# A three-stage transformer layer on one core: Pool's fills, P's low halves, expert weight rows, the router and the turned slots rearranged

## The chip, the cores and the metric

One NeuronCore of a Trainium2 chip runs the whole program. The metric is the time of one execution on the device in microseconds; less is better. TensorE is PE in the profile, VectorE is DVE, ScalarE is ACT, GpSimd (called Pool here) is POOL, SyncE is SP.

## The reference, cut to what matters

`x` is 512 tokens of 512 numbers, `ctx` 8192 rows of 512. Three layers follow each other, each on a layer norm of `x` and added back to it.

```python
# 1: slot attention, three iterations, with a GRU as the update
Pn = rmsnorm(P, input_norm_w); k = Pn @ Wk.T; v = Pn @ Wv.T
for _ in range(3):
    q = rmsnorm(slots, slot_norm_w) @ Wq.T
    attn = softmax(q @ k.T * scale, axis=-2)
    attn = attn / (attn.sum(-1, keepdims=True) + EPS)
    slots = gru_cell(attn @ v, slots, gru_wi, gru_wh, gru_bi, gru_bh)
# 2: causal attention, 16 heads of 32, rotary q and k with an rms norm
out = softmax(mask(rms(rope(q)) @ rms(rope(k)).T / sqrt(32))) @ v @ w_out.T
# 3: 6 experts of width 256, the best 2 of them per token
q = tanh(x @ proj_w.T / 0.3); logits = -(6 - q @ anchors.T) / 2 / temp
w = softmax over the two largest logits, 0 elsewhere
out = sum_e w[e] * (gelu(x @ w1[e]) @ w2[e])
```

## The kernel before, in words

All engines run their own instruction streams, written out by hand, and meet through semaphores; what stands first in an engine's stream runs first. Nearly all products are made of three fp16 ones: each operand is a high half plus a low half (`split_low` and its kin make the low one), and `PARTS3` says which are multiplied.

**The slots.** Slots lie transposed in `h32` (512 features in 4 chunks `c` of 128 partitions, 512 slots along the columns). Each iteration streams the 64 tiles of the context. At its end `slot_sums` adds up the attention weights on TensorE, VectorE puts their reciprocals on four diagonals (`spread`, L1013, tile `diag`), TensorE broadcasts them, and the updates are scaled. Then four gates `a` = 0 to 3, one per chunk: TensorE makes six products each (`unit_part`, units u0 to u0+5), of 12 instructions, the first three from the old slots `hs`, the last three from the updates `qu`. VectorE and ScalarE take turns over one gate: tanh of r (L739), first step (L1151), second (L1154), third, which adds unit u0+4 (L1160), tanh of n (L747), difference (L1165), tanh of z (L751), and the last two steps (L1168, L1170), which write `h32` and count `h_new`. TensorE waits for `h_new` of gate a-2 ahead of gate a.

In the last iteration VectorE also makes `tail_tables`, in the middle of which it waits for Pool's `power` (count `aw_pow`). Pool makes its fills for the heads as soon as the last tile is used: `ka[96:128]` (L542, 32 partitions x 8192 columns), ones in `v_high` (L544), zeros in `junk` (L545); then that `power`.

**Turning back, and the layer norm.** TensorE turns `h32` with 16 transposes into banks 4 to 7, all of them behind the last gate's products, the last chunk's four behind the last `h_new`. Then it works through 12 filler products (`busy`) and the turns of the normed tiles. `layer_norm_by_tile` on VectorE does per tile of 128 tokens: add the slots to `x1` (L1182), statistics (L908), their mean and variance (L909), add epsilon (L910). Pool makes the power, VectorE the normed tile (L903) one tile later and the low half (L881) two tiles later. ScalarE makes the high half (L763).

**Query, key and value.** Twelve products `qkv(n)`: n = 0 to 3 query tiles, 4 to 7 key tiles, 8 to 11 value tiles. Eight rounds of rotary and norm over VectorE, ScalarE and Pool follow (Pool: L560, L567, L574), and `turn_qk` and `keep_qk` (L1215 on VectorE) bring the heads' rows into `qa` and `ka`.

**The heads.** Each head h has scores twice. `s_product` (four pieces k, banks 4 to 6) gives VectorE the row maxima (L1238, four reductions), from which `set_m` makes two fp16 halves (L1244, L1245). `turn_m` turns them on TensorE (L1628), `keep_m` on ScalarE (L810) copies the 32 x 512 result into rows 96 to 127 of `qa`. `st_product` then makes the transposed scores with the maximum already taken off, in two groups g of 512 and 768 columns (`P_SPAN`). ScalarE takes the exponential twice per group, in fp32 (L818) and as the fp16 high half `p_hi` (L821). VectorE subtracts for the low half `p_lo` (`low_p`, L1254). `pv` multiplies with the values. `normal` divides two heads by their sums (L1260, L1263), `att_halves` (ScalarE, L825) and `att_rest` (VectorE, L1268) split four heads, SyncE turns them by DMA, and `attention_out(g)` multiplies with the output weights. TensorE's order in head h: `st_product(h)`, `turn_m(h+1)`, `s_product(h+2)` k = 0 to 2, `pv(h-1)`, `s_product(h+2, 3)`. Behind the heads: `attention_out(0)` once `normal(6)` is done, `pv(15)`, and the other three.

**The experts.** A second layer norm by tile, with fillers of 3, 5, 5, 5 and 5 products about TensorE's turns. `keep_xn` (L839) keeps an fp32 copy of each turned tile for the router, `hidden(q)` are the twelve first products, `expert_out(q)` the second ones. The router is 16 fp32 products of 6 columns behind `hidden(0)`; a chain of 18 small VectorE instructions follows, to `w_set`. The six weights per token are turned, and `weight_rows(e)` spreads row e over 128 partitions with an fp32 product for `weigh` (L1345).

The rows that the change names, as they stand before:

```python
            pool.wait_ge(acc_done, 1 + ITERS * (NT + 1))
            pool.memset(ka[96:P], S_MAX).then_inc(tail_set, 1)
            pool.wait_ge(tail_set, 1)
            pool.memset(v_high[:, :, :, HD:HD + 1], 1.0).then_inc(tail_set, 1)
            pool.memset(junk[:, :], 0.0).then_inc(tail_set, 1)
            pool.wait_ge(tail_set, 3)
            pool.wait_ge(aw_step, 2)
            power(aw[:, 65:66], aw[:, 66:67], 1, aw_pow)
```

## Time and profile before

| | us |
|---|---|
| median of three runs | 1542.4 (1540.48 to 1543.84) |
| the profiled execution | 1542.82 |
| its span in the trace | 1541.0 |
| granted TensorE clock, mean | 0.991 |

| engine | busy us | share of the span |
|---|---|---|
| TensorE products | 1490.5 | 97% |
| VectorE | 888.2 | 58% |
| ScalarE | 604.3 | 39% |
| Pool | 116.6 | 8% |

Times below are microseconds from the span's start, unless marked ns. A line of the timeline gives start, length, engine, line of the kernel, operation, what is written from what, and how many instructions are merged in it; in brackets the idle time before it and what ended that. The last tile of the third iteration ends near 1244, the heads run from about 1367 to 1437, the experts from 1463 to the end.

### The profile page before, as it was taken

What the parts mean: (1) busy time and instruction counts of PE and PEld (TensorE: products, weight loads), DVE (VectorE), ACT (ScalarE), POOL (GpSimd) and SP (SyncE); (2) the same over time, 40 slices, a digit from 0 to 9 for tenths busy, and PEclk for the clock granted to TensorE, in tenths of its full rate; (3) what the DMA queues carried; (4) which work ended last, traced back from release to release, by engine and by line L of the source; (5) the groups of instructions that cost most, each with busy time, mean ns of one, the idle gap of its engine ahead of it and who ended that gap; (6) DMA issues with size and microseconds to landing.
All of it is one profiled execution on the core that took longest, in us unless ns stands there. A gap on an engine that the chain in (4) does not pass through costs nothing. (4 is left out here: it accounts for less than half of the span.)

```text
span 1541.0 us, 23829 instructions
## 1 busy us (share of the span) xinstructions
PE 1490.5 (97%) x7400; PEld 689.3 (45%) x7400; DVE 888.2 (58%) x1888; ACT 604.3 (39%) x1145; POOL 116.6 (8%) x226
## 2 busy tenths in 40 slices
PE   9999999999999999999999999999999989887799
PEld 5444444444444444444444444444444434455343
DVE  2478777777535555455555266666655562769632
ACT  1854554444222444443332134444433211479421
POOL 0111111111000000000000000000000020430000
PEclk9999999999999999999999999999999999989999
DMA  8266666555334332321121323333321212000000
GB/s 315 80 183 185 193 184 172 155 148 151 109 97 103 96 109 95 109 82 54 48 85 46 101 76 96 104 101 102 102 80 50 82 41 76 1 1 11 19 1 28
DMA packets 150319, 149.12 MB, mean 97 GB/s; under 512 B 87680, under 2 KB 87936, under 8 KB 150272
## 3 DMA queue, kind: packets, MB, share of 16 engines
q1 hardware_dynamic: 150000, 147.46, 32.8%
q0 software_dynamic: 272, 1.05, 0.2%
q8 instruction: 27, 0.44, 0.1%
q14 instruction: 20, 0.16, 0.0%
HBM read 105.48 MB, written 25.17 MB: 85 GB/s over the span
## 5 line engine op out<-in xcount | busy, mean ns | idle before, releaser
L1361 PE MATMUL banks<-qu,pt 128*128 128x512 f16 x2304 | 529.4, 379 | 5.9 <-DVE qu L1034 3.4
L1361 PE MATMUL banks<-ah,pn 128*128 128x512 f16 x2304 | 528.8, 379 | 2.5 <-DVE ah L1063 2.3
L1361 PEld LDWEIGHTS banks<-qu,pt 128*128 128x128 f16 x2304 | 224.6, 98 | 280.3 <-DVE ea L1043 5.4
L1361 PEld LDWEIGHTS banks<-ah,pn 128*128 (+1 forms) x2304 | 223.2, 98 | 280.2 <-issue 14.9
L670 ACT ACTIVATE ea<-banks,st 128x512 f32<-128x512 f32 x192 | 149.2, 777 | 506.8 <-DVE st L1053 506.8
L1063 DVE SCALAR_TENSOR_TENSOR ah<-ea,st,ah 128x512 f16<-128x512 f32 x192 | 144.4, 752 | 151.6 <-ACT ah L675 151.6
L1051 DVE TENSOR_REDUCE st<-banks 128x1 f32<-128x512 f32 x192 | 132.6, 691 | 109.4 <-PE banks L1361 109.4
L1361 PE MATMUL banks<-pn 128*128 128x512 f16 (+1 forms) x608 | 166.6, 432 | 4.4 <-DVE pn L1263 3.3
L675 ACT ACTIVATE ah<-ea,st 128x512 f16<-128x512 f32 x192 | 138.5, 722 | 81.7 <-DVE st L1061 81.7
L1066 DVE SCALAR_TENSOR_TENSOR acc<-ea,st,acc 128x512 f32<-128x512 f32 x192 | 143.3, 746 | 0.0
L1361 PE MATMUL banks<-hs,wr 128*128 128x512 f16 x576 | 130.9, 383 | 0.2
L1361 PEld LDWEIGHTS banks<-pn 128*128 128x128 f16 (+1 forms) x608 | 70.8, 119 | 93.7 <-issue 36.7
L1361 PE MATMUL banks<-qu,wr 128*128 128x512 f16 x432 | 95.8, 379 | 0.4 <-ACT qu L590 0.4
L1361 PEld LDWEIGHTS banks<-hs,wr 128*128 128x128 f16 x576 | 56.8, 99 | 71.7 <-issue 8.3
L1059 DVE RECIPROCAL st<-st 128x1 f32<-128x1 f32 x192 | 31.0, 162 | 89.5 <-ACT ea L670 86.3
L482 POOL TENSOR_TENSOR st<-st 128x1 f32<-128x1 f32 (+1 forms) x78 | 45.8, 587 | 381.9 <-DVE st L1027 177.1
L1361 PEld LDWEIGHTS banks<-qu,wr 128*128 128x128 f16 x432 | 42.0, 98 | 52.2 <-ACT qu L590 1.3
L1151 DVE TENSOR_SCALAR ea<-banks,st,gb 128x512 f32<-128x512 f32 x12 | 9.7, 810 | 84.2 <-ACT ea L739 84.2
L881 DVE SCALAR_TENSOR_TENSOR pn<-cx,st,pn 128x512 f32 (+1 forms) x64 | 48.1, 752 | 8.8 <-DVE pn L1021 0.9
L739 ACT ACTIVATE ea<-banks,gb,st 128x512 f32<-128x512 f32 x12 | 9.3, 779 | 92.7 <-PE banks L1361 92.7
L1053 DVE TENSOR_SCALAR st<-st 128x1 f32<-128x1 f32 x192 | 41.0, 214 | 6.8
L499 POOL TENSOR_TENSOR st<-st 128x1 f32<-128x1 f32 x64 | 19.7, 307 | 283.4 <-ACT junk L666 283.4
(222 smaller groups left out, 1056.0 us busy)
## 6 DMA issues: line engine op xcount, KB each, us to landing
pt<-pt_scratch SPq DMA_DIRECT2D x128, 256.0 KB, 2.6
wr<-weight_units SPq DMA_DIRECT2D x84, 256.0 KB, 2.6
cx<-in_ctx SPq DMA_DIRECT2D x64, 256.0 KB, 2.9
pt_scratch<-pt SPq DMA_DIRECT2D x64, 256.0 KB, 2.9
weight_units<-wr SPq DMA_DIRECT2D x28, 256.0 KB, 3.0
cx<-in_wqkv_t SPq DMA_DIRECT2D x24, 256.0 KB, 2.8
cx<-in_w_t SPq DMA_DIRECT2D x24, 256.0 KB, 2.7
cx<-in_w SPq DMA_DIRECT2D x24, 256.0 KB, 2.7
```

The source lines that it names most:

```text
L482: pool.tensor_tensor(dst, src, st[:, 0:1].to_broadcast([P, n]), ALU.pow).then_inc(done, 1)
L499: pool.tensor_tensor(st[:, 44 + j:45 + j], st[:, 40 + j:41 + j], st[:, 1:2], ALU.add).then_inc(cx_ms, 1)
L670: act.activation(ea[:, j % 2], SC[j % 2][:, :], ACT.Exp, bias=st[:, 80 + j % 2:81 + j % 2], scale=st[:, 25:26], accum_out=st[:, 84 + j % 2 ...
L675: act.activation(ah[:, j % 2, 0], ea[:, j % 2], ACT.Copy, scale=st[:, 92 + j % 2:93 + j % 2]).then_inc(attn_high, 1)
L881: dve.scalar_tensor_tensor(dst, src, scale, high, ALU.mult, ALU.subtract).then_inc(done, 1)
L1051: dve.reduce_max(st[:, 88 + b:89 + b], SC[b][:, :], AX.X).then_inc(soft_step, 1)
L1053: dve.tensor_scalar(st[:, 80 + b:81 + b], st[:, 88 + b:89 + b], st[:, 28:29], None, ALU.mult)\
L1059: dve.reciprocal(st[:, 90 + b:91 + b], st[:, 84 + b:85 + b]).then_inc(soft_step, 1)
L1063: dve.scalar_tensor_tensor(ah[:, b, 1], ea[:, b], st[:, 92 + b:93 + b], ah[:, b, 0], ALU.mult, ALU.subtract)\
L1066: dve.scalar_tensor_tensor(acc[:, :], ea[:, b], st[:, 92 + b:93 + b], acc[:, :], ALU.mult, ALU.add)\
L1151: dve.tensor_scalar(ea[:, 2], A[2][:, :], st[:, 27:28], gb[:, 8 + a:9 + a], ALU.mult, ALU.add).then_inc(gate_step, 1)
L1361: return pe.matmul(o, w, r, start=start, stop=stop, **kw)
```

## The change

Six things are done.

1. Pool first waits for `aw_step` and makes its `power`, then fills; `ka`'s upper rows in four pieces of four heads.
2. The larger group (768 columns) of every low half `p_lo` is made by Pool, the smaller (512) stays with VectorE; two semaphores take the place of one. `keep_m` goes from ScalarE to VectorE. `normal(6)` goes from the end of head 15 to head 14. The low halves of v are made two and two behind the first two heads' maxima. The last value product is issued in two parts, the second behind the first scores.
3. The expert weights are split into three fp16 terms (18 rows in place of 6), turned in fp16, copied, and spread with one fp16 product per expert; the scale goes into `weigh`.
4. The router's products for tile i-1 stand behind the turn of tile i, those of the last behind `hidden(0)`; fillers are 3, 5, 2 and 2 products.
5. Three chunks of the slots are turned ahead of the last gate's units u0+3 to u0+5. VectorE adds those 384 columns to `x1` and takes their statistics between the second and third step of the last gate, and the last 128 columns afterwards.
6. The picker matrix is made for 18 rows with one reduction more.

```diff
-            pool.memset(ka[96:P], S_MAX).then_inc(tail_set, 1)
-            pool.wait_ge(tail_set, 1)
+            pool.wait_ge(aw_step, 2)
+            power(aw[:, 65:66], aw[:, 66:67], 1, aw_pow)
+            pool.wait_ge(aw_pow, 1)
+            for n in range(4):
+                pool.memset(ka[96:P, 4 * n:4 * n + 4], S_MAX).then_inc(tail_set, 1)
+            pool.wait_ge(tail_set, 4)
...
+            def low_p(h):
+                a, b = P_SPAN[1]
+                pool.wait_ge(e_set, 2 * h + 2)
+                pool.wait_ge(p_high, 2 * h + 2)
+                if h >= 2:
+                    pool.wait_ge(pv_mm, h - 1)
+                pool.tensor_tensor(p_lo[h % 2][:, a:b], e32[h % 2][:, a:b], p_hi[h % 2][:, a:b], ALU.subtract).then_inc(p_low_rest, 1)
+
+            for h in range(H):
+                low_p(h)
...
-                    act.wait_ge(p_low, 2 * (h - 1))
+                    act.wait_ge((p_low_first, p_low_rest)[g], h - 1)
...
-                if h + 1 < H:
-                    keep_m(h + 1)
                 exps(h, 1)
...
+                    if a == C - 1 and final:
+                        dve.wait_ge(x1_in, 16)
+                        for i in range(TT):
+                            dve.wait_ge(back_turned, i + 1)
+                            post(dve.tensor_tensor(x1[:, i, 0:D - P], x1[:, i, 0:D - P], ps[4 + i][:, 0:D - P], ALU.add))
+                        dve.wait_ge(vec, count[0])
+                        for i in range(TT):
+                            post(dve.bn_stats(slot_stats[:, i, 0], x1[:, i, 0:D - P]))
                     dve.wait_ge(unit_used, unit + 5)
...
+            def slot_tile_stats(i):
+                dve.wait_ge(back_turned, TT + i + 1)
+                step(dve.tensor_tensor(x1[:, i, D - P:D], x1[:, i, D - P:D], ps[4 + i][:, D - P:D], ALU.add))
+                step(dve.bn_stats(slot_stats[:, i, 1], x1[:, i, D - P:D]))
+                step(dve.bn_aggr(st[:, 120 + 2 * i:122 + 2 * i], slot_stats[:, i]))
...
                     for k in range(4):
                         s_maximum(h, k)
                     set_m(h)
-                if h == 0:
-                    for i in range(TT):
-                        low_v(i)
+                for i in range(2 * h, 2 * h + 2):
+                    low_v(i)
+                if h == 0:
+                    keep_m(0)
             for h in range(H):
-                low_p(h, 0)
+                if h + 1 < H:
+                    keep_m(h + 1)
+                low_p(h)
                 if h + 2 < H:
                     for k in range(4):
                         s_maximum(h + 2, k)
                     set_m(h + 2)
-                low_p(h, 1)
-                if h >= 3 and h % 2 == 1:
+                if 3 <= h < H - 1 and h % 2 == 1:
                     normal((h - 3) // 2)
+                if h == H - 2:
+                    normal(H // 2 - 2)
...
+            step(dve.scalar_tensor_tensor(wt, ex..., S_R, top..., ALU.mult, ALU.mult))
+            step(dve.tensor_copy(w3[:, :, 0:NE], wt))
+            step(dve.tensor_tensor(w_rest, wt, w3[:, :, 0:NE], ALU.subtract))
+            step(dve.tensor_copy(w3[:, :, NE:2 * NE], w_rest))
+            dve.tensor_tensor(w3[:, :, 2 * NE:W3], w_rest, w3[:, :, NE:2 * NE], ALU.subtract).then_inc(w_set, 1)
             dve.wait_ge(w_turned, 1)
-            dve.tensor_scalar(rb[0:NE, :], ps[6][0:NE, :], st[0:NE, 5:6], None, ALU.mult).then_inc(wT_kept, 1)
+            dve.tensor_copy(rb16, ps[6][0:W3, :].bitcast(F16)[:, 0:K]).then_inc(wT_kept, 1)
...
                     unit_part(u0 + 2, B[2], hs, True, True)
+                    if it == ITERS - 1 and a == C - 1:
+                        pe.wait_ge(h_new, C * ITERS - 1)
+                        for i in range(TT):
+                            for c in range(C - 1):
+                                ins = turn(ps[4 + i][:, c * P:(c + 1) * P], h32[:, c, i * P:(i + 1) * P])
+                            ins.then_inc(back_turned, 1)
                     unit_part(u0 + 3, B[0], qu, False, True, ready=updates_ready if a == 0 else None)
...
+            qkv(3 * TT - 1, range(C // 2))
...
             for k in range(4):
                 s_product(0, k)
+            qkv(3 * TT - 1, range(C // 2, C))
             turn_m(0)
...
             for i in range(TT):
-                busy(5 if i else 3, ps[7])
+                busy((3, 5, 2, 2)[i], ps[7])
                 turn_xn(1, i)
-            busy(5, ps[6])
+                if i >= 1:
+                    router(i - 1)
...
-                mm(ps[6 + e % 2][:, :], pick[:, e], rb[0:NE, :]).then_inc(wb_mm, 1)
+                mm(ps[6 + e % 2][:, :], pick[:, e], rb16).then_inc(wb_mm, 1)
```

## Rows read from the trace of the kernel before

**Rows 1.** Windows: busy us of each engine, granted clock, DMA share, in heads and experts

```profile
1390.00:1400.00 10.00, 8.03 (x144) 5.67 (x144) 9.79 (x26) 9.85 (x14) 0.00 (x0) 1.00 0.01 2
...
1500.00:1510.00 10.00, 10.00 (x45) 4.21 (x44) 2.67 (x4) 2.41 (x4) 0.00 (x0) 1.00 0.00 0
```

**Rows 2.** Timeline, from the slot sums to gate 1: second iteration, then third

```profile
830.73 0.95 PE L1361 MATMUL banks<-ones,acc 128*128 128x1 f32 x8
...
832.12 0.88 DVE L1013 TENSOR_SCALAR diag<-sm,st 128x128 f32<-128x128 f32 x4
...
846.18 7.93 PE L1361 MATMUL banks<-hs,wr 128*128 128x512 f16 x36
...
1244.31 0.95 PE L1361 MATMUL banks<-ones,acc 128*128 128x1 f32 x8
1244.55 6.92 POOL L542 MEMSET pn<- 32x8192 f16 x1 [102.39 <-PE banks L1361]
...
1245.71 6.79 DVE L1013 TENSOR_SCALAR diag<-sm,st 128x128 f32<-128x128 f32 x4
...
1267.98 7.93 PE L1361 MATMUL banks<-hs,wr 128*128 128x512 f16 x36
```

**Rows 3.** Timeline, last gate, turned slots, layer norm, first query product

```profile
1312.29 0.75 DVE L1160 SCALAR_TENSOR_TENSOR ea<-banks,st,ea 128x512 f32<-128x512 f32 x1 [0.24 <-PE banks L1361]
...
1314.60 1.48 PE L1364 MATMUL banks<-sm,h 128*128 128x128 f32 x12
...
1324.44 2.76 PE L1361 MATMUL banks<-pn 128*128 128x512 f16 x12
```

**Rows 4.** Windows (columns as in rows 1), behind the `diag` copies

```profile
1252.00:1256.00 4.00, 3.45 (x6) 1.25 (x7) 1.80 (x5) 0.00 (x0) 0.35 (x1) 0.50 0.00 0
```

**Rows 5.** Timeline of the heads: last exponentials of head 0, 15; one head; a turn

```profile
1369.28 0.40 PE L1628 MATMUL banks<-hf,junk 128*32 128x128 f16 x4 [1.76 <-DVE junk L1245]
...
1375.83 0.98 ACT L821 ACTIVATE h<-banks,aw 128x768 f16<-128x768 f32 x1
...
1403.37 1.68 DVE L1238 TENSOR_REDUCE aw<-banks 128x1 f32<-128x512 f32 x4
...
1405.40 0.96 DVE L1254 TENSOR_TENSOR ea<-qu,h 128x768 f16<-128x768 f32 x1
1406.28 0.20 DVE L1260 RECIPROCAL aw<-banks 128x8 f32<-128x8 f32 x1
...
1406.92 0.68 DVE L1268 TENSOR_TENSOR pn<-pn 128x512 f16<-128x512 f32 x1
1407.52 0.68 DVE L1254 TENSOR_TENSOR h<-pn,h 128x512 f16<-128x512 f32 x1
...
1435.90 1.01 ACT L821 ACTIVATE h<-banks,aw 128x768 f16<-128x768 f32 x1
```

**Rows 6.** Timeline of the rotary stage: VectorE's copy, Pool's subtraction

```profile
1341.56 0.68 DVE L1215 COPY cx<-banks 96x1024 f16<-96x1024 f16 x1
...
1342.95 1.15 POOL L574 TENSOR_TENSOR ea<-wr,ea 128x512 f16<-128x512 f32 x1
```

**Rows 7.** Timeline of the second iteration: Pool's sums beside VectorE

```profile
614.31 0.19 POOL L523 TENSOR_TENSOR aw<-aw 128x1 f32<-128x1 f32 x1 [4.99 <-ACT junk L656]
...
619.51 0.74 DVE L1066 SCALAR_TENSOR_TENSOR acc<-ea,st,acc 128x512 f32<-128x512 f32 x1
619.58 0.73 POOL L523 TENSOR_TENSOR aw<-aw 128x1 f32<-128x1 f32 x1 [5.08 <-ACT junk L656]
```

**Rows 8.** Timeline, end of the attention

```profile
1438.65 4.69 PE L1361 MATMUL banks<-pn 128*128 128x512 f16 x12 [3.35 <-DVE pn L1263]
...
1444.12 0.21 DVE L1260 RECIPROCAL aw<-banks 128x8 f32<-128x8 f32 x1 [4.93 <-PE banks L1361]
```

**Rows 9.** Groups by form, PE, from 1438: busy us, mean ns

```profile
L1361 PE MATMUL banks<-rb,ea 6*128 6x512 f32 x12 | 6.5, 631 | 0.0
...
L1361 PE MATMUL banks<-pj,pn 128*128 128x6 f32 x32 | 3.6, 251 | 0.0
```

More of the change, by code:

```diff
@@ L280, in slot_kernel @@
         qm = junk[:, :].rearrange("p (s i d) -> p s i d", s=4, i=TT)
+        slot_stats = diag[:, 0, 0:2 * TT * 6].rearrange("p (i k s) -> p i k s", i=TT, k=2)
+        rb16 = rb[0:W3, 0:K // 2].bitcast(F16)
+        w3 = acc[:, 0:TT * W3 // 2].bitcast(F16).rearrange("p (t e) -> p t e", t=TT)
         tab = rb[:, :].rearrange("p (w t d) -> p w t d", w=4, t=TT)
@@ L845, in _ @@
             keep_xn(TT - 1)
-            act.wait_ge(z_mm, 1)
-            act.activation(rope_t[:, 0, 0:TT * NE], ps[3][:, 0:TT * NE], ACT.Tanh, scale=1 / QUANT_TEMP).then_inc(router_exps, 1)
+            act.wait_ge(z_mm, TT)
+            act.activation(rope_t[:, 0, 0:TT * NE], ps[6][:, 0:TT * NE], ACT.Tanh, scale=1 / QUANT_TEMP).then_inc(router_exps, 1)
             def gelu(q):
@@ L898, in layer_norm, with layer_norm_by_tile @@
                                       ALU.subtract, ALU.mult).then_inc(done, 1)
-            def layer_norm_by_tile(src, dst, powers, done, make, follow):
+            def layer_norm_by_tile(src, dst, powers, done, tile_stats, follow):
                 def norm(i):
@@ L1176, in _ @@
             iterations(dve, iteration)
-            dve.wait_ge(x1_in, 16)
-            def add_slots(i):
-                dve.wait_ge(back_turned, i + 1)
-                step(dve.tensor_tensor(x1[:, i], x1[:, i], ps[4 + i][:, :], ALU.add))
+            def slot_tile_stats(i):
[3 more added lines that the diff above has]
+                step(dve.bn_aggr(st[:, 120 + 2 * i:122 + 2 * i], slot_stats[:, i]))
             def low_x(n, i):
@@ L1246, in set_m, with keep_m, low_p @@
                     .then_inc(m_set, 1)
[L1248 to L1251 removed]
+            def keep_m(h):
+                dve.wait_ge(m_turned, h + 1)
+                dve.tensor_copy(qa_rows(h, slice(96, P)), S_BANK[2][96:P, :].bitcast(F16)[:, K:2 * K]).then_inc(m_kept, 1)
+            def low_p(h):
+                a, b = P_SPAN[0]
+                dve.wait_ge(e_set, 2 * h + 1)
+                dve.wait_ge(p_high, 2 * h + 1)
                 if h >= 2:
                     dve.wait_ge(pv_mm, h - 1)
[L1254 removed]
+                dve.tensor_tensor(p_lo[h % 2][:, a:b], e32[h % 2][:, a:b], p_hi[h % 2][:, a:b], ALU.subtract).then_inc(p_low_first, 1)
             def normal(pair):
@@ L1554, in _ @@
             iterations(pe, iteration)
-            pe.wait_ge(h_new, C * ITERS - 1)
-            for c in range(C):
-                if c == C - 1:
-                    pe.wait_ge(h_new, C * ITERS)
-                for i in range(TT):
-                    ins = turn(ps[4 + i][:, c * P:(c + 1) * P], h32[:, c, i * P:(i + 1) * P])
-                    if c == C - 1:
-                        ins.then_inc(back_turned, 1)
+            pe.wait_ge(h_new, C * ITERS)
+            for i in range(TT):
+                turn(ps[4 + i][:, (C - 1) * P:D], h32[:, C - 1, i * P:(i + 1) * P]).then_inc(back_turned, 1)
             def turn_xn(n, i):
@@ L1570, in turn_xn, with qkv @@
                 ins.then_inc(xn_turned, 1)
-            def qkv(n):
+            def qkv(n, chunks=range(C)):
                 w, i = n // TT, n % TT
@@ L1578, in qkv @@
                     pe.wait_ge(xh_low, i + 1)
-                for c in range(C):
+                for c in chunks:
                     for pi, (a, b) in enumerate(PARTS3):
@@ L1602, in _ @@
             turn_xn(0, 3)
-            for n in range(1, 3 * TT):
+            for n in range(1, 3 * TT - 1):
                 qkv(n)
-                if n >= 3 and n - 3 < 2 * TT:
+                if n >= 3:
                     turn_qk(n - 3)
+            qkv(3 * TT - 1, range(C // 2))
             pe.wait_ge(qk_kept, 2 * TT)
@@ L1690, in _, with router @@
                 attention_out(g)
+            def router(i):
+                pe.wait_ge(x32_set, i + 1)
+                for c in range(C):
+                    ins = mm(ps[6][:, i * NE:(i + 1) * NE], xnT[:, c, i * P:(i + 1) * P], pj[:, c * NE:(c + 1) * NE], c == 0, c == C - 1)
+                ins.then_inc(z_mm, 1)
             for i in range(TT):
-                busy(5 if i else 3, ps[7])
+                busy((3, 5, 2, 2)[i], ps[7])
                 turn_xn(1, i)
-            busy(5, ps[6])
+                if i >= 1:
+                    router(i - 1)
             def hidden(q):
@@ L1720, in _ @@
             hidden(0)
-            pe.wait_ge(x32_set, TT)
-            for i in range(TT):
-                for c in range(C):
-                    ins = mm(ps[3][:, i * NE:(i + 1) * NE], xnT[:, c, i * P:(i + 1) * P], pj[:, c * NE:(c + 1) * NE], c == 0, c == C - 1)
-            ins.then_inc(z_mm, 1)
+            router(TT - 1)
             hidden(1)
```

62 lines of the change are left out of this document (30 added, 32 removed).

## The prediction, made before the change was run

> **What bounds the kernel now.** I read the page first. TensorE is busy nearly all the time, so I asked where it isn't: the windows of ten microseconds over the tail [rows 1]. There the reader should see two kinds of stretch. In the heads of the attention VectorE and ScalarE are both almost full and TensorE has gaps. In the expert layer TensorE is full and the others have time, so anything taken from TensorE there shortens the kernel. Next I took the last end of the slot loop, where VectorE's `diag` copies stand out, and laid the third iteration beside the second, which runs the same code [rows 2]. Then I followed the gates' end and the layer norm by the timeline [rows 3], the clock by a window [rows 4], the heads by the starts on VectorE and ScalarE [rows 5], and the end of the attention by the chain of waits, read as a timeline [rows 8]. The streaming over the context, 1240 us of the span, isn't touched.
>
> **Pool fills moved.** Now Pool fills ka's upper rows as soon as the last tile is used, one instruction of 6.92 us. VectorE's four `diag` copies, ready then, take 6.79 us, where the same four take 0.88 us one iteration earlier, and TensorE's broadcast waits for them. From the slot sums to the first product of gate 1 the second iteration needs 846.18 - 830.73 = 15.45 us, the third 1267.98 - 1244.31 = 23.67 us [rows 2]. The difference, 8.2 us, holds the wait and the half clock that follows it [rows 4]. The change lets Pool first do the power that `tail_tables` waits for, then fill in four pieces of 1.73 us, during the gates. There VectorE may meet one piece, at most 1.7 us, in gate 0. TensorE waits for gate 0's result only ahead of gate 2, two stretches like the 7.93 us one of [rows 2] later, so this is hidden. The fills must only end before the heads, 100 us on. I take the whole -8.2; bounds -8.2 and -6.5.
>
> The Trainium skill ("SBUF — State Buffer", Who interferes with whom) says that a VectorE copy in a two-port mode and a GpSimd instruction exclude each other for the whole instruction, the one that came second waiting. The trace agrees for this pair: 6.79 us under the fill, 0.88 us without. By that rule too the gain would be 8.2 us.
>
> **Slots turned in two parts.** Twelve of the sixteen transposes go ahead of the last three gate products, and eight VectorE instructions go between the second and third step of the last gate. TensorE: 12 transposes, 1.48 us busy, some 1.35 net, ahead of work that VectorE waits for [rows 3]. VectorE: four adds and four statistics over 384 of 512 columns. Over 512 such an instruction lasts 0.68, and the next can start 0.60 behind it (as the low half at 1407.52 does, [rows 5]); 384 columns then take 0.55, and the next starts after 0.47. I price the statistics like the adds: 8 x 0.47 and a wait in the middle, 3.9 us. Is there a gap to hide it? The step behind it, L1160, had waited only 0.24 us for TensorE. The second step ends at 1312.05 now, so the third would start at 1312.05 + 1.35 + 3.9 = 1317.3 instead of 1312.29: 5.0 later. One microsecond is won back, as ScalarE's tanh of z, which was what the fourth step waited for, is no longer so. The last slots come 3.9 us later. In return each of four tiles has add and statistics over 128 columns (0.29 each) instead of 512: 4 x 0.8 = 3.2 us. Alone this gives +0.7; the wait of the turned tiles behind the first query product makes it about +1.1.
> But TensorE now stands idle from about 1315.7 to 1321.0, 5.3 us. Behind the wait for the `diag` copies the granted clock was 0.50 [rows 4], the lower of the two levels, and behind one of 3.35 us twelve 512-column products took 4.7 us instead of 12 x 0.22 [rows 1, 8]. Ahead of the first turn of xn stand twelve such filler products. At half rate, started at 1321.8, they end near 1326.5. Then come the first turn (0.4), the high half (0.6), the low half (0.7) and their hand-overs, and the first query product moves from 1324.44 to 1328.3: +3.9 [rows 3]. This is what I take; bounds +1.1 (clock kept) and +4.5. The rope stage behind it runs on Pool's pace and gives nothing back.
>
> **Heads.** A head now costs (1435.90 - 1375.83)/15 = 4.0 us [rows 5]. Both engines are near it. ScalarE loses `keep_m` and is then no longer near it. VectorE loses the larger low half (0.88 start to start), and gets `keep_m`: 32 partitions x 512 columns of fp16 from PSUM. The nearest row is a COPY of 1024 such columns at 0.68 us [rows 6]; nothing is under 0.20 [rows 5]. Half the columns over a floor of 0.15 give 0.42, 0.38 to the next start. The new thing is that `keep_m` stands in VectorE's own order directly behind `set_m`, with TensorE's turn between: 0.05 + 0.40 + 0.03 = 0.48 us in which VectorE stands. Its loop: 0.38 + low half 0.60 + maxima and `set_m` 2.03, 2.10 to the end of the last, + 0.48 = 3.56. `normal` (1406.28 to 1406.92, 0.64) fills that gap every second head and adds 0.16; `att_rest` (to 1407.52, 0.60) comes every fourth. Mean 3.56 + 0.08 + 0.15 = 3.79, that is 0.21 less than now, 14 times: -3.0. The start: the split of the last value product lets the first scores go 1.2 us sooner (their inputs were kept, TensorE was still multiplying). The order on VectorE, with two low halves of v behind the second head's maxima, spends this again. The last heads have no maxima any more, and there ScalarE's lost `keep_m` and the earlier `normal` count: -1.7. Together -4.7.
> Against it: the larger low half on Pool. A Pool subtraction of this kind over 512 columns takes 1.15 us [rows 6], so 768 take 1.73. It has to be done before `pv`, about 2.8 us after the exponentials, and that fits into 3.8. What it meets on VectorE is open. A Pool add of 0.19 us elsewhere took 0.73 where it began 0.07 us into a VectorE instruction with two SBUF inputs [rows 7]. VectorE has two such a head, the low half and the second step of `set_m`, and a Pool pass begins at about the end of each head's exponentials, where VectorE is in its maxima; it reaches into `set_m` by some 0.3 us in half of the heads or so. I take +0.1 a head, +1.5 in all; bounds 0 and 1.73 a head. Heads: -3.2.
>
> The same section of the Trainium skill says that a VectorE instruction with two SBUF inputs and a GpSimd instruction that reads SBUF exclude each other. The trace agrees in one direction [rows 7]; that VectorE waits for Pool's reads no row shows. By that rule the waits above are certain wherever the two meet, without it the heads would give -4.7.
>
> **End of the attention.** Now 7.2 us pass from the last exponential (1435.90 + 1.01) to `normal(7)` at 1444.12 [rows 5, 8]: low half, `normal(6)`, `attention_out(0)` at half clock, `pv(15)`. Afterwards `normal(6)` is done in head 14, and `attention_out(0)` runs while ScalarE does head 15. The chain is Pool's pass 1.78, `pv(15)` 0.8: 2.6 us. -4.6; if the clock falls there all the same, the twelve products end 2.3 late, so bounds -2.3 and -4.6.
>
> **Router.** Four tiles of 3.6/4 = 0.9 us [rows 9]; three go from behind `hidden(0)` to between the turns. Each waits for a copy of the turned tile that ScalarE makes behind the next high half, so the last turns and `hidden(0)` itself come later, about as much as is saved. I take 0; bounds -2.7 and +2.7 (less filler, hence a colder clock).
>
> **Weight rows.** Six fp32 products are 12 passes of 6.5 us on the full engine [rows 9]. In fp16 each is one pass at 10.0/45 = 0.22 [rows 1]: 1.3. -5.2. Four more steps of VectorE, 0.85 us, come before `w_set`; TensorE has two hidden products, over 5 us, to cover 5.5. The scale in `weigh` has idle cover.
>
> **Sum.** -8.2 + 3.9 - 3.2 - 4.6 + 0 - 5.2 = -17.3. The profiled execution took 1542.82 (span 1541.0): 1525.5. The median shown is 0.4 below it: 1525.1, say 1525.
>
> **Rivals.** (1) The clock holds through the slots' gap: +1.1 for +3.9, 1522. For it: the gap's end is near the length at which the clock fell. Chance 0.2. (2) Pool and VectorE shut each other out often enough to eat the heads' gain: 1528. For it [rows 7]. 0.15. (3) The clock falls among the router's narrow products or before `attention_out(0)`: +2.5, 1527.5 to 1530. 0.15. (4) The far side: Pool's pass lies in the way of VectorE's low half in every head. Each costs 1.73, the loop 5.5, 14 x 1.5 = +21 for -3.2: 1549, slower. It decides from 1.2 us a head. Against it: Pool begins with the last exponential, the low half of the next head is ready two exponentials after that. 0.03. (5) The fills do not give their gain, because what VectorE waits for isn't the fill: 1533. The second iteration speaks against it. 0.03. The forecast, 1522.5 to 1527: 0.44.
>
> The range 1517 to 1532 takes (1) to (3), also two of them together, and a `keep_m` at either end. Under 0.2%, 3 us, a change can't be told: faster 0.96, same 0.01, slower 0.03.
>
> **What would show it.** `diag` copies all near 0.28 us and gate 1 of the third iteration 15.5 us after the sums; the last slots about 4 us later against the gate products and a granted clock of 0.5 behind; a period of 3.7 to 3.9 a head, VectorE waiting about 0.5 us for L1628's turn; 2.6 us from the last exponential to `normal(7)`; no weight row over 0.4 us. Wrong, if Pool's pass is much over 1.73 or low halves on VectorE wait over 1 us.

## The result, and the profile after

| | before | after |
|---|---|---|
| median us | 1542.56 (4 runs, 1540.48 to 1543.84) | 1533.26 (4 runs, 1532.01 to 1534.18) |
| profiled execution, its span | 1542.82, 1541.0 | 1532.01, 1530.2 |

Ratio 0.9939, 95% interval 0.9924 to 0.9954: 9.3 us faster, where 17.5 were forecast, and outside the range. Laid stretch by stretch over the trace of before:

| stretch | before | after | difference | forecast |
|---|---|---|---|---|
| slot sums to gate 1 | 23.67 | 15.46 | -8.2 | -8.2 |
| gate 1 to the first rotary reduction | 61.63 | 64.63 | +3.0 | +3.9 |
| from there to the last exponential's end (heads) | 107.30 | 107.73 | +0.4 | -3.2 |
| to `normal(7)` | 7.21 | 2.86 | -4.35 | -4.6 |
| first add of attention to `hidden(0)` | 12.86 | 17.89 | +5.0 | 0, with the next line |
| `hidden(0)` to the turned weights | 12.96 | 10.94 | -2.0 | |
| from there to the end | 64.96 | 60.56 | -4.4 | -5.2 |

The 1244 us ahead of the slot sums differ by up to 2 us between profiles of kernels that don't touch them (1243.75 to 1245.80), so below the stretches carry more than the medians. The 6.1 us between `normal(7)` and the first add are the same in both and left out of the table. Two terms failed: the heads and the router.

Windows of after (columns as in [rows 1], which its first two answer to; the third answers to [rows 4]; the fourth is the start of the heads; the last is the router among the turns):

```profile
1390.00:1400.00 10.00, 7.68 (x143) 5.85 (x144) 8.63 (x23) 8.74 (x12) 3.61 (x3) 1.00 0.01 2
...
1500.00:1510.00 10.00, 10.00 (x47) 4.37 (x46) 2.52 (x4) 2.41 (x4) 0.00 (x0) 1.00 0.01 2
...
1252.00:1256.00 4.00, 3.79 (x18) 1.43 (x16) 3.29 (x10) 1.41 (x2) 1.50 (x2) 1.00 0.29 88
1368.00:1376.00 8.00, 7.27 (x63) 4.62 (x62) 5.31 (x11) 6.42 (x8) 2.35 (x2) 0.50 0.00 0
...
1452.00:1462.00 10.00, 8.63 (x30) 5.62 (x31) 2.07 (x7) 1.83 (x4) 0.00 (x0) 0.50 0.00 0
```

The experts are as full as they were. In the heads VectorE and ScalarE have more than one microsecond in ten free now, and still the heads aren't shorter: what was freed there went into waits. And the router's ten microseconds run on the lower clock.

Timeline of after, the parts that answer to [rows 2, 3, 8]:

```profile
1244.04 0.95 PE L1397 MATMUL banks<-ones,acc 128*128 128x1 f32 x8
...
1245.43 0.88 DVE L1023 TENSOR_SCALAR diag<-sm,st 128x128 f32<-128x128 f32 x4
...
1255.05 1.86 DVE L1001 TENSOR_SCALAR aw<-aw 128x32 f32<-128x32 f32 x1 [0.51 <-POOL aw L489]
...
1304.91 1.95 DVE L1173 TENSOR_TENSOR pn<-pn,banks 128x384 f32<-128x384 f32 x4
1306.89 1.94 DVE L1176 BATCH_NORM_STATS2 diag<-pn 128x6 f32<-128x384 f32 x4
1308.75 0.73 DVE L1178 SCALAR_TENSOR_TENSOR ea<-banks,st,ea 128x512 f32<-128x512 f32 x1
...
1312.48 1.11 PE L1400 MATMUL banks<-sm,h 128*128 128x128 f32 x4 [4.88 <-DVE h L1188]
1313.38 3.83 PE L1397 MATMUL banks<-pn,hf 128*128 128x512 f16 x12
...
1430.86 2.75 PE L1397 MATMUL banks<-pn 128*128 128x512 f16 x12
...
1431.99 1.64 POOL L600 TENSOR_TENSOR ea<-qu,h 128x768 f16<-128x768 f32 x1 [1.98 <-issue]
```

The reader should see the four `diag` copies at 0.88 us; the one VectorE instruction that met a piece of the fill, 1.86 us, hidden; eight instructions for the slots, 3.9 us ahead of the third step (L1178); TensorE's 4.88 us of idle time behind them and the twelve fillers at 3.83 us; and at the end `attention_out(0)`, 2.75 us long, which begins with the last exponential and ends together with Pool's last pass, behind which `pv(15)` follows.

Timeline of after, one head on VectorE, with Pool's pass (answers to [rows 5]):

```profile
1390.63 0.43 DVE L1269 COPY cx<-banks 32x512 f16<-32x512 f16 x1 [0.49 <-PE banks L1667]
1391.09 0.69 DVE L1277 TENSOR_TENSOR ea<-qu,h 128x512 f16<-128x512 f32 x1
1391.81 1.68 DVE L1257 TENSOR_REDUCE aw<-banks 128x1 f32<-128x512 f32 x4
1391.93 1.64 POOL L600 TENSOR_TENSOR ea<-qu,h 128x768 f16<-128x768 f32 x1 [2.14 <-issue]
1393.53 0.18 DVE L1263 TENSOR_SCALAR junk<-aw 128x4 f16<-128x4 f32 x1
1393.74 0.18 DVE L1264 SCALAR_TENSOR_TENSOR junk<-aw,junk 128x4 f16<-128x4 f32 x1
...
1394.58 0.43 DVE L1269 COPY cx<-banks 32x512 f16<-32x512 f16 x1
```

`keep_m` (L1269) waits 0.49 us for the turn, as forecast (0.48). But from `keep_m` to the low half it takes 0.46 us, forecast 0.38, and from the low half to the maxima 0.72, forecast 0.60: nothing overlaps there. Pool's pass lies beside the maxima, which read PSUM, and ends at 1393.57, just as `set_m` (L1263, L1264) begins.

Timeline of after, the router on TensorE:

```profile
1450.42 0.60 PE L1400 MATMUL banks<-sm,pn 128*128 128x128 f32 x4
1452.19 1.88 PE L1397 MATMUL banks<-pj,pn 128*128 128x6 f32 x8 [1.18 <-ACT pn L851]
1453.92 1.01 PE L1397 MATMUL banks<-pn,hf 128*128 128x512 f16 x2
1454.73 1.06 PE L1400 MATMUL banks<-sm,pn 128*128 128x128 f32 x4
1456.97 1.88 PE L1397 MATMUL banks<-pj,pn 128*128 128x6 f32 x8 [1.18 <-ACT pn L851]
1458.70 4.52 PE L1397 MATMUL banks<-pn 128*128 128x512 f16 x12
```

Each of the three tiles between the turns waits 1.18 us for `keep_xn` (L851), and the turn of the next tile (L1400) stands behind it.

### The profile page after: what moved, and what is told of

It reads as the page before. It is cut to its first block, busy times and chain, and to the rows that moved or that the text cites. A ratio compares the mean times of both kernels' runs of the same rounds, so it can differ in the third digit from the quotient of the medians.

```text
span 1530.2 us, 23821 instructions
## 1 busy us (share of the span) xinstructions
PE 1482.5 (97%) x7383; PEld 688.9 (45%) x7383; DVE 881.8 (58%) x1901; ACT 594.3 (39%) x1129; POOL 144.7 (9%) x245
## 4 chain that ended last, share of the span: by engine, by line
PE 84%; DVE 8%; ACT 3%; issue 2%; POOL 1%; DMA 0%; DVEq 0%; ACTq 0%; POOLq 0%
PE banks L1397 82%; DVE aw L1257 1%; PE banks L1631 1%; ACT qu L609 0%; POOL ea L583 0%; DVE ea L1053 0%; DVE ea L1142 0%; PE banks L1400 0%; ACT ea L645 0%; ACT ea L639 0%; DVE rb L1025 0%; ACT pn L633 0%; DVE h L1277 0%; DVE hs L893 0%; DVE qu L1139 0%
```

## The experiments

A "stretch" is one of the table above. Every time of an experiment is a median of 4 runs or more, its ratio is to the kernel before.

**Router back behind hidden(0).**

```diff
-                busy((3, 5, 2, 2)[i], ps[7])
+                busy(5 if i else 3, ps[7])
                 turn_xn(1, i)
-                if i >= 1:
-                    router(i - 1)
+            busy(5, ps[6])
...
             hidden(0)
-            router(TT - 1)
+            for i in range(TT):
+                router(i)
```

> The changed kernel with the router's four tiles behind hidden(0) and fillers of 3, 5, 5, 5 and 5 again. Theory: putting the router between the turns is what lengthens the stretch from normal(7) to the turned expert weights (34.9 us after the change, 31.9 before it), because TensorE waits there for ScalarE's copies in its own order and with few fillers falls to half clock. Then this kernel has about 31 us there (31.9 less the part that the fp16 weights save) and its span is 2.5 to 4 us shorter than 1530.2. Rival: the 3 us come from the four more VectorE steps ahead of w_set; then the stretch stays at 34 us or more and the time does not change.

1531.08 us, 0.9921 (0.9905 to 0.9938). To `hidden(0)` 12.87 us, as before; but from there to the turned weights 14.70, where before took 12.96. Two stretches together 27.57 against 28.83: the order costs 1.3 us net. From `normal(7)` to the turned weights it takes 33.7 us, between the 31 of the theory and the 34 of the rival. A window shows why not less:

```profile
1458.00:1466.00 8.00, 8.00 (x35) 4.88 (x35) 3.65 (x15) 1.27 (x3) 0.00 (x0) 0.59 0.00 0
```

The 32 narrow products run in one piece from 1456.9 to 1461.3. The granted clock fell at 1459.5, with TensorE busy all the time, and stayed low for 6.8 us; in the kernel before it was low for 3.4 us, directly behind the same piece.

**Slots in one part.** The transposes, adds and statistics as they stood before; all else stays.

> The changed kernel with all sixteen transposes, adds and statistics of the slots behind the last gate again. Theory: eight VectorE instructions on the last gate's chain and the half clock behind TensorE's idle time cost 3.0 us from gate 1 to the first rotary reduction (64.6 us after the change, 61.6 before). Then 61.6 us here, span about 1527.2. Rival: the part is free and the 3 us are due to the moved fills; then 64.6 stays.

1530.23 us, 0.9919 (0.9902 to 0.9935). Gate 1 to the rotary stage is 61.63 us again, exactly that of before, and the twelve fillers take 2.75 us: this part of the change costs 3.0 us, the fillers' low clock with it, as expected. In other profiles with the same slot code the fillers take up to 4.48 us and the stretch 64.6 to 65.3, so the cost is 3.0 to 3.7.

**Slots in two parts, one step earlier.** The twelve transposes stand ahead of unit u0+2, VectorE's eight instructions ahead of the gate's first step, which has TensorE's products to wait for.

> The changed kernel with the first part of the turned slots moved again: TensorE's twelve transposes between units u0+1 and u0+2 of the last gate, VectorE's four adds and four statistics at the head of the last gate, where VectorE otherwise waits 10 us for the tanh of r. Theory: the part is good and only its place was wrong. Then the last slots come 1.3 us later than with everything behind (the transposes), not 3.9, TensorE's idle time is short, the clock stays at full speed, and from gate 1 to the first rotary reduction pass 60 to 61.5 us instead of 64.6: span about 1526. Rival: the transposes and the finer tiles eat it: 63 us or more.

1530.24 us, 0.9917 (0.99 to 0.9933). The last `h_new` comes 50.43 us behind gate 1 (49.12 before, 52.92 after), but from there to the rotary stage it still takes 11.79 us: 62.22 in all, 0.6 worse than undivided and between theory and rival. VectorE's share is hidden; the smaller tiles behind it win only 0.7 us (11.79 for 12.51). What leads to the first query product there are TensorE's idle gap and the cold fillers (3.89 us for twelve); that they are the reason was read from the trace and not tried.

**keep_m back on ScalarE, Pool's pass stays.**

> The changed kernel with keep_m on ScalarE; the larger low half stays on Pool. Two readings of why VectorE's instructions no longer overlap in the heads (the maxima start 0.72 us behind the start of the low half, before the change 0.60). (A) keep_m reads and writes partitions 96 to 127, and an instruction that changes the partitions from those of the one ahead starts only when that one is done: then the distance is 0.60 again. (B) It is Pool's pass beside VectorE: then it stays 0.72. Time: ScalarE is the bound again with 3.85 us a head and 0.13 for att_halves, so a period near 3.9 to 4.0 and the span within 2 us of 1530.2 either way.

1539.93 us, 0.9988 (0.9978 to 0.9999), 6.7 slower than the change. The first reading held (from low half to maxima 0.60 us or so again), the time did not: 4.33 us a head. Pool's pass now falls on `set_m`:

```profile
1393.34 0.18 DVE L1270 TENSOR_SCALAR junk<-aw 128x4 f16<-128x4 f32 x1
1393.38 1.64 POOL L600 TENSOR_TENSOR ea<-qu,h 128x768 f16<-128x768 f32 x1 [2.21 <-ACT h L840]
1393.56 1.50 DVE L1271 SCALAR_TENSOR_TENSOR junk<-aw,junk 128x4 f16<-128x4 f32 x1
```

Four columns, two SBUF inputs, 1.50 us instead of 0.18, ending with Pool's pass. So VectorE does wait for Pool's reads, which [rows 7] showed only the other way round. Six instructions of `set_m` stand so in this profile, 6.9 us in all, and each ends with Pool's pass: about as much as the time that the kernel lost.

**The larger low half back on VectorE, keep_m stays there.**

> The changed kernel with the larger low half back on VectorE, keep_m staying there: what the Pool pass is worth alone. Theory (VectorE's order is the bound of the heads): its loop of 3.78 and 3.95 grows by the 0.88 us of that instruction, less the part of keep_m's wait of 0.49 that it covers and the stalls against Pool, so 4.6 to 4.8 a head and some 9 us on the kernel, 1541 to 1543. Rival (Pool's pass and VectorE shut each other out for nearly as much as it takes off): less than 4.3 a head, 1536 or less.

1539.98 us, 0.9984 (0.9974 to 0.9993). 4.43 us a head and 6.7 us slower than the change: both between theory and rival. Pool's pass is gone here, so this loss has another cause than the one above: VectorE has both the wait for the turn and the 0.88 us of the larger low half. How much is the clock's isn't known: the lower level covers 19 us of these heads, against 12 after.

**Both back.**

> The changed kernel with both edits of the head loop undone (keep_m on ScalarE, the larger low half on VectorE); the early normal(6), the split value product and all else stay. Theory (the two edits together are worth nothing or a little less than nothing: 0.21 us a head of cover won, the same lost to held and locked instructions): the mean from head to head is 4.0, the two low halves of the last head bring 0.5 to 1 us more behind the last exponential, and the time is 1532.5 to 1534. Rival (the edits do save something that a longer start hides): the mean is 4.1 or more, time 1535 and over.

1532.64 us, 0.9941 (0.9924 to 0.9958): the same time as with both edits, as expected. From the start of the first to the end of the last exponential 63.18 us, after 63.56. The four together:

| `keep_m` on | larger low half on | median us | first to last exponential, us |
|---|---|---|---|
| ScalarE | VectorE | 1532.64 | 63.18 |
| ScalarE | Pool | 1539.93 | 69.01 |
| VectorE | VectorE | 1539.98 | 69.65 |
| VectorE | Pool | 1533.26 | 63.56 |

Each edit alone costs about 7 us, the second one gives them back. For Pool's pass the rows of after above say how: with `keep_m` and its wait ahead of the maxima, `set_m` begins at 1393.53 and Pool's pass ends at 1393.57; without them it falls into the pass. And with `keep_m` and its wait on VectorE the larger low half has to go, since VectorE needs 4.43 us a head for both. The totals hide that the low clock fell differently: 5 us of it in the heads with both back, 12 after, and 1.1 us more lost in the router's stretch with both back. From the first rotary reduction to `normal(7)` it takes 109.85 us with both back and 110.1 to 110.6 with both edits.

**low_p ahead of keep_m.**

```diff
             for h in range(H):
+                low_p(h)
                 if h + 1 < H:
                     keep_m(h + 1)
-                low_p(h)
```

> The changed kernel with one swap in VectorE's order of the heads: low_p(h) first, keep_m(h+1) behind it. Theory (the round trip set_m, turn on TensorE, keep_m is what stands on VectorE): low_p covers the 0.49 us for which keep_m waits now, and heads without normal take 0.46 + 0.72 + 1.72 + 0.39 = 3.3 us on VectorE, those with it stay at 3.95, so the mean of 4.02 falls to 3.75 to 3.85 and the kernel ends 2.5 to 4 us earlier, near 1529.5 to 1530.5. Rival (the ring through ScalarE or Pool sets the period, and VectorE only waits elsewhere): keep_m's wait vanishes, another one of the same size stands at low_p or at the maxima, and the time is 1533.

1532.9 us, 0.9938 (0.9921 to 0.9955): no change to be measured, as the rival said. The wait of `keep_m` is gone, and pairs of heads without `att_rest` take 3.5 and 4.1 us instead of 3.78 and 3.95; part of it came back elsewhere:

```profile
1392.51 1.64 POOL L600 TENSOR_TENSOR ea<-qu,h 128x768 f16<-128x768 f32 x1 [1.93 <-issue]
...
1393.66 0.53 DVE L1263 TENSOR_SCALAR junk<-aw 128x4 f16<-128x4 f32 x1
...
1400.21 1.64 POOL L600 TENSOR_TENSOR ea<-qu,h 128x768 f16<-128x768 f32 x1 [2.00 <-issue]
...
1401.31 0.58 DVE L1263 TENSOR_SCALAR junk<-aw 128x4 f16<-128x4 f32 x1
```

Pool's pass ends at 1394.15 and 1401.85; L1263, one input and 0.18 us by itself, ends 0.04 us later both times; it stands so in 11 of 16 heads, 3.8 us in all. Heads 4 to 12 take 3.88 us each on the mean instead of 3.98 (3.94 in profiles with little low clock in the heads). In this profile a piece of low clock fell on a late head, another on `attention_out(0)`, and the router's stretch was 1.1 us longer.

**Low halves of v ahead of the second head's maxima.**

```diff
-                for i in range(2 * h, 2 * h + 2):
-                    low_v(i)
                 if h == 0:
+                    for i in range(TT):
+                        low_v(i)
                     keep_m(0)
```

> The changed kernel with all four low halves of v and keep_m(0) ahead of the second head's maxima on VectorE, as the low halves stood in the kernel before. Theory (the first exponential comes 7.9 us behind the first maxima instead of 5.3, because TensorE's first transposed scores wait for the last low half, and the whole loop behind it is that much later): 5.6 to 6.0 us to the first exponential, and the kernel ends 1.3 to 2.2 us earlier, 1531 to 1532. Rival (VectorE bounds the first heads, so the second head's maxima and set_m, 2 us, are only moved behind the first exponential): the first two intervals grow by as much and the time is 1533.

1532.41 us (1529.49 to 1533.89), 0.9934 (0.9917 to 0.9951). The medians don't tell the two apart. The stretch does: first maxima to first exponential 5.73 us instead of 7.91, and to the last one's end 68.51 against 69.86 to 71.52 in profiles of the changed order (69.86 where the clock was low for 3.4 us at the start of the heads, as here, 71.5 where it was low for 10.2). 1.3 us of the 2.2 count through.

**Five fillers, tiles left between the turns.** `busy((3, 5, 5, 5)[i], ps[7])`.

> The changed kernel, the router's tiles left between the turns, but five fillers ahead of each of the last two turns instead of two. Theory (TensorE's order costs most: each tile waits 1.18 us for ScalarE's copy while the next turn stands behind it): the three waits stay, and from the first add of attention to hidden(0) it takes 15.5 to 18 us even if the clock now holds, for 12.9 with the turns free. Rival (too little filler, and the cold clock, is all of it): the clock stays at 1.00, the stretch takes 13 to 14 us, and the kernel ends 4 us earlier, 1529.

1531.43 us (1528.95 to 1534.22), 0.9927 (0.9907 to 0.9947). To `hidden(0)` 19.60 us, longer than expected:

```profile
1449.00 1.33 PE L1397 MATMUL banks<-pj,pn 128*128 128x6 f32 x8 [1.17 <-ACT pn L851]
1450.19 2.29 PE L1397 MATMUL banks<-pn,hf 128*128 128x512 f16 x5
1452.28 0.98 PE L1400 MATMUL banks<-sm,pn 128*128 128x128 f32 x4
1454.43 1.06 PE L1397 MATMUL banks<-pj,pn 128*128 128x6 f32 x8 [1.17 <-ACT pn L851]
1455.34 1.24 PE L1397 MATMUL banks<-pn,hf 128*128 128x512 f16 x5
1456.42 1.01 PE L1400 MATMUL banks<-sm,pn 128*128 128x128 f32 x4
1458.61 1.88 PE L1397 MATMUL banks<-pj,pn 128*128 128x6 f32 x8 [1.18 <-ACT pn L851]
```

The three waits stay and the clock falls all the same: too little filler isn't the cause.

**Router tiles where their copy is there already.** Tile 0 behind turn 1, tile 1 behind turn 3, tiles 2 and 3 behind `hidden(0)`; five fillers ahead of turn 3 instead of two.

> The changed kernel with the router's tiles put where their copy is there already: tile 0 behind the turn of tile 1, tile 1 behind the turn of tile 3, tiles 2 and 3 behind hidden(0), and five fillers ahead of the last turn. Theory (TensorE's order makes the next turn wait for ScalarE's copy, three times 1.18 us, and the cold clock follows from that): from the first add of attention to hidden(0) it takes 12.9 to 13.8 us for 17.9 now, the clock stays up there, from hidden(0) to the turned weights 10 to 13, and the kernel ends 3 to 6 us earlier, 1527 to 1530. Rival (the narrow products themselves bring the clock down, wherever they stand, as the 32 in one piece did in the run with the router back): the clock falls behind the last ones, hidden(0) to the turned weights takes 14 to 15, and no more than 1 to 2 us come back, 1531 to 1532.

1528.18 us, 0.9908 (0.9892 to 0.9925): 14.80 and 10.08 us in the two stretches. Tile 0 still waited 1.17 us and the clock was low for 3.4 us from the middle of that tile on; that this is why it isn't 12.9 is likely and not shown.

**Router tiles in the last gap.**

```diff
-                busy((3, 5, 2, 2)[i], ps[7])
+                busy((3, 5, 5, 5)[i], ps[7])
                 turn_xn(1, i)
-                if i >= 1:
-                    router(i - 1)
+            router(0)
+            router(1)
...
             hidden(0)
-            router(TT - 1)
+            router(2)
+            router(3)
```

> The changed kernel with nothing of the router between the turns (3, 5, 5, 5 fillers as in the kernel before), tiles 0 and 1 behind the last turn, where TensorE ran five fillers and waited, tiles 2 and 3 behind hidden(0). Theory: the turns go at their old pace and the two tiles (1.9 us) fill the gap of 1.6 us: 12.9 to 13.4 us to hidden(0), and 10 to 10.5 from there to the turned weights, VectorE's steps behind the last tile being what ends it; 1.4 us less than with the tiles behind turns 1 and 3, so 1526.5 to 1527. Rival (sixteen narrow products in a row ahead of hidden(0) bring the clock down): hidden(0) at half clock, 12 to 14.5 us in the second stretch, 1528 to 1530.

1527.2 us, 0.9905 (0.9888 to 0.9921). 13.00 and 10.06 us: 5.8 less than after. TensorE's rows, then one window:

```profile
1451.96 0.60 PE L1400 MATMUL banks<-sm,pn 128*128 128x128 f32 x4
1452.40 1.85 PE L1397 MATMUL banks<-pj,pn 128*128 128x6 f32 x16
1454.11 2.75 PE L1397 MATMUL banks<-pn 128*128 128x512 f16 x12
1456.69 1.84 PE L1397 MATMUL banks<-pj,pn 128*128 128x6 f32 x16
1458.40 5.34 PE L1397 MATMUL banks<-pn 128*128 128x512 f16 x24
1464.17 0.39 PE L1775 MATMUL banks<-hf,acc 128*18 128x128 f16 x4 [0.44 <-DVE acc L1371]
```

```profile
1448.00:1458.00 10.00, 8.89 (x61) 6.15 (x59) 5.67 (x15) 3.85 (x7) 0.78 (x1) 1.00 0.01 2
```

About the same part of the kernel as in after's window of 1452 to 1462, at twice the clock. It stayed up behind both pieces of sixteen narrow products. The order without the waits isn't enough for that: with the router back there are no such waits either, and the clock fell at the 32 products in one piece.

**Fills alone, on the kernel before.**

```diff
-            pool.memset(ka[96:P], S_MAX).then_inc(tail_set, 1)
-            pool.wait_ge(tail_set, 1)
+            pool.wait_ge(aw_step, 2)
+            power(aw[:, 65:66], aw[:, 66:67], 1, aw_pow)
+            pool.wait_ge(aw_pow, 1)
+            for n in range(4):
+                pool.memset(ka[96:P, 4 * n:4 * n + 4], S_MAX).then_inc(tail_set, 1)
+            pool.wait_ge(tail_set, 4)
...
-            pool.wait_ge(tail_set, 3)
-            pool.wait_ge(aw_step, 2)
-            power(aw[:, 65:66], aw[:, 66:67], 1, aw_pow)
+            pool.wait_ge(tail_set, 6)
...
```

> The kernel before with nothing but Pool's fills moved: the power first, then ka's upper rows in four pieces. Theory: 8.2 us between the slot sums and gate 1 and nothing given back later, 1534.3. Rival (the rope stage, which goes by Pool and DMA, or the heads, whose clock depends on what comes ahead, give some of it back): 1536 to 1540.

1535.17 us, 0.9954 (0.9938 to 0.9971). Slot sums to gate 1 15.46 us; no stretch behind it gives anything back. The span is 7.7 shorter and not 8.2 because the slot sums themselves came 0.9 later in this profile.

**Together: slots in one part, router in the last gap, low_p first.**

> The changed kernel with the slots turned in one part, the router's tiles 0 and 1 behind the last turn and 2 and 3 behind hidden(0), and low_p ahead of keep_m on VectorE. If the three are independent: 1533.3 - 3.0 (slots) - 6.5 (router) - 0.4 to 1.5 (low_p first) = 1522.3 to 1523.5. Rival (the cold stretches of the clock only move to another place): 1525 to 1527.

1523.91 us, 0.9883 (0.9866 to 0.9899), 0.4 above the expected range. Added up from the three measured alone (3.0, 6.1 and 0.4 off 1533.26) it would be 1523.8: the three are independent within the noise. low_p ahead of `keep_m` shows next to no gain here too: 69.63 us from the first maxima to the end of the last exponential, 69.86 with the router edit alone.

**The same with the low halves of v first.**

> The best version so far (slots in one part, router tiles in the last gap and behind hidden(0), low_p ahead of keep_m; 1523.9) with the same order of the low halves of v. Theory: 1522 to 1522.8. Rival: 1523.9.

1521.4 us, 0.9861 (0.9845 to 0.9878), the fastest version: 21 us under the kernel before, 11.9 under the change. The medians lie 2.5 us apart, the two profiled spans 3.0. Of these 3.0 the heads give 1.15; nearly all the rest is the streaming part, which ended 1.75 earlier in this profile and which the edit doesn't touch. So the order is worth about 1.2 us here.

## Why the prediction was wrong, step by step

**Pool fills: right**, -8.2 us, shown alone. The meeting with VectorE cost 1.86 us under a piece of the fill, hidden as said.

**Slots: mechanism right, size 0.9 off.** VectorE's eight instructions are 3.9 us as worked out (1304.91 to 1308.75), TensorE stood idle and the fillers ran cold. They took 3.83 us and not 4.7, so +3.0; in other profiles with the same slot code it is up to +3.7. Rival (1), the clock holds, fell.

**End of attention: right** (-4.35 for -4.6). In profiles with the low clock on `attention_out(0)` it is -3.2, inside the bounds. The earlier `normal(6)` was not taken back alone; the gain rests on the stretch.

**Weight rows: right, a little large** (-4.4 for -5.2). I took 0.22 us for an fp16 row; it is 0.32 from start to start where a full product follows (one starts at 1483.66, the product behind it at 1483.98). And the 6.5 us of before counted the ends that overlap the products behind them. From the start of each row to the next product that isn't one, the six rows hold TensorE 6.1 us before and 1.8 after, which is -4.3 of the -4.4. This part wasn't taken back alone either.

**Router: the step that failed, first.** I wrote that the last turns come later "about as much as is saved" and put 0. I had named the wait for ScalarE's copy, and not followed what stands behind it on TensorE: `router(i-1)` waits until ScalarE has made the high half of tile i and then the copy of tile i-1, 1.18 us, and only then comes turn i+1. From turn 2 to turn 3 it takes 4.3 us instead of 1.6. The low clock comes on top, rival (3). More filler in the same order removes neither the waits nor the low clock (19.6 us to `hidden(0)`); with the tiles out of the way the clock stayed up and 5.8 us came back. What was measured: +3.0 instead of 0, outside the term's own bounds. An order that fits was worth -2.8 against before.

**Heads: the step that failed, second.** -3.2 forecast, +0.4 measured. I count by the start of each head's last exponential. From the first rotary reduction to head 0's it takes 46.4 us, before 46.2: +0.15, forecast 0. From head 0's to head 12's it takes 48.40 us, before 48.46: -0.1, where 0.11 a head were forecast, -1.3. From head 12's to head 15's it takes 11.9 us, before 11.6: +0.3, where the rest of the forecast lies, -1.9.

(a) The last heads: a term that wasn't there. I took -1.7 for them, because ScalarE loses `keep_m` and `normal` comes earlier. Timeline of before, then of after:

```profile
1424.29 0.98 ACT L821 ACTIVATE h<-banks,aw 128x768 f16<-128x768 f32 x1
...
1432.30 0.98 ACT L821 ACTIVATE h<-banks,aw 128x768 f16<-128x768 f32 x1
...
1418.91 1.00 ACT L836 ACTIVATE h<-banks,aw 128x768 f16<-128x768 f32 x1
...
1427.24 0.99 ACT L836 ACTIVATE h<-banks,aw 128x768 f16<-128x768 f32 x1
...
1430.84 1.02 ACT L836 ACTIVATE h<-banks,aw 128x768 f16<-128x768 f32 x1
```

The last head takes 3.60 us in both kernels (1432.30 to 1435.90, 1427.24 to 1430.84): the kernel before has no `keep_m` there any more, and ScalarE is full with four exponentials and `att_halves`. The two heads ahead of it take 8.3 us after and 8.0 before. At about 2 us this is the largest piece of the miss. No experiment was made on it; most other profiles show 3.60 too, none less than 3.59.

(b) The loop. I had 3.56 us without `normal`; it is 3.78. `keep_m` 0.08 longer, and 0.12 between low half and maxima. Because of the experiments I can say that this goes with `keep_m` on VectorE: on ScalarE the 0.12 is gone. The Trainium skill ("VectorE: DVE Perf Modes", Two Vector instructions with no wait between them) gives as a model that a Vector instruction starts only when every earlier one has ended if an input of it begins in another group of 32 partitions than the first input of the last instruction that read that memory, or its output in another group than the last output into that memory. `keep_m` reads and writes partitions 96 to 127, its neighbours begin at 0; the trace agrees with the rule (0.46 = 0.43 + 0.03, and 0.72 = 0.69 + 0.03). In steady state a group of four heads takes 3.78 + 3.95 + 3.85 + 4.48 = 16.06, in the form of before 3.85 + 4.37 + 3.85 + 4.16 = 16.23: 0.04 a head won, where the forecast had 0.11 net of the lock.

(c) The start. I wrote that the order on VectorE "spends this again". The first exponential comes 2.6 us later behind the first maxima, for 1.25 won ahead of them, but by head 0's last exponential all but 0.15 of that is made up: the term was right. The order of the low halves of v would still have given 1.3 us.

(d) The clock. The lower level covers 12 us of after's heads, 10 of those of before: 10.2 us at their start in both, of which part lies ahead of the first exponential, and after has a second piece from 1407.7 to 1411.1. Three profiles of other kernels with the same head code have 3.4 us at the start, no second piece, and need 61.95 us instead of 63.56. 1.26 of these 1.6 us lie in the first four heads (15.26 for 16.52), so most of it goes with the long piece at the start. The same three profiles lose 1.1 us on `attention_out(0)` instead, where their low clock falls. Why it falls on one place or the other stays open.

Rival (2), Pool and VectorE shut each other out: the exclusion is real in both directions. In the changed order `set_m` mostly comes behind Pool's pass; in after three of its instructions stand for it (0.62, 1.04 and 0.48 us for 0.18), 1.6 us of standing in all, near the 1.5 that I had put. It decides the neighbours: with `keep_m` on ScalarE it costs 7 us. By the rule of the Trainium skill that the prediction weighed ("SBUF — State Buffer", Who interferes with whom) the waits are certain wherever the two meet; the runs now agree in the direction that [rows 7] left open, 1.50 us for 0.18. Rivals (4) and (5) fell.

The end of attention, fills and weight rows gave nearly what they should, so the direction stood. Between the two profiled executions 10.8 us were won where the sum had 17.3; the missing 6.5 are heads 3.6, router 3.0, weight rows 0.8 and end of attention 0.25, less 0.9 from the slots and 0.3 from the start of the kernel. The median after lies another 1.25 above its profiled execution.

## What to carry to other kernels

Before moving work into an idle gap of an in-order engine, ask not only whether it fits but when its input is there, and what stands behind it: put it one place later than looks natural. Price the last rounds of a loop by their own rows: what a change takes off the loop may be gone from them already. Where two engines shut each other out, an idle wait may be what keeps them apart; run both edits, one and the other before you judge either. Read an edit from its own stretch, since the clock's low pieces and the streaming part move the total by 2 us.

## What the runs showed of the hardware that was not expected

- A VectorE instruction of four columns took 1.50 us (two SBUF inputs, `keep_m` on ScalarE) and 0.53 and 0.58 us (one input, fp32 to fp16, low_p first), each ending within 0.04 us of Pool's subtraction over 768 columns; alone each takes 0.18. That subtraction takes 1.64 us.
- VectorE instructions on either side of one that begins at partition 96 don't overlap: 0.72 us from start to start instead of 0.60 for 512 columns.
- From the start of an fp16 product with 18 rows and 512 columns to the start of one with 128 rows it takes 0.32 us, to another one with 18 rows 0.23; between two with 128 rows it is 0.22.
- The granted clock fell from 2.4 to 1.2 GHz at the end of, or right behind, 32 products of 6 columns in one piece, with TensorE never idle (1459.5 to 1466.3 with the router back, 1469.9 to 1473.3 in the kernel before), and stayed at 2.4 around two pieces of 16.
